# A two-layer graph network: turns of 3456 edges instead of 3584, and a new order around them

### What does this kernel compute?

```python
h = jnp.maximum(_layernorm(x, axis=-1), 0.0)
for r in range(num_rels):                      # 16 relations
    mask = etypes == r
    msg = msg + h_src * mask[:, None].astype(feat.dtype) @ weight[r]
x = x + jax.ops.segment_sum(msg, dst, num_segments=feat.shape[0])
...
h = jnp.maximum(_layernorm(x, axis=-1), 0.0)
rel_weights = jnp.einsum('rb,bio->rio', coeff, basis)     # 32 relations
agg = segment_sum(h[src], receivers * 32 + relation_types)
out = einsum('nri,rio->no', agg, rel_weights) / max(in_degree, 1)[:, None]
x = x + out + h @ self_weight + bias
```

### Which lines change?

Blocks have 3456 edges, so there are 58 turns per layer, with ten gathered tiles in group A and nine in group B; the 1024 sender edges per turn stay. In each turn VectorE copies y of group A directly behind send 3, makes the key one-hot 3 behind send 4, and makes the first slots of group A at the end of the turn before. In layer zero the two subtractions that split h run on GpSimd instead of VectorE (the change calls this layer one, counting from one). Before the loop the sender broadcast goes into another buffer and no longer waits for the plan, ScalarE's offsets and VectorE's first one-hots move ahead of the plan, and TensorE's small matmuls for the plan go ahead of its transposes; the clearing of accT follows the first gathers.

```diff
-    BLK = 3584
+    BLK = 3456
+    TILES = [10, 9]
+    SBEG = sum(TILES) * P
-    UNIT = [(0, 4), (4, 7), (7, 10)]
+    UNIT = [[(0, 4), (4, 7), (7, 10)], [(0, 3), (3, 6), (6, 9)]]
+    HOT = [[(0, 5), (5, 10)], [(0, 5), (5, 9)]]
+    ROWS = [TILES[b] * NW for b in range(2)]
-        srcB = flat[:, 0:SE]
+        srcB = scratch[:, 0:SE].bitcast(i32)
-        offset = flat[:, at:at + SE // 2].bitcast(bf16)
+        offset = scratch[:, SE:SE + SE // 2].bitcast(bf16)
...   # SyncE, before the loop
-                    sp.wait_ge(s_codeT, 1)
-                    sp.wait_ge(s_srows, 1)
+                    sp.wait_ge(s_w1ps, 1)
                 else:
                     sp.wait_ge(s_offset[0], total + 1)
                     sp.sem_inc(s_fetch, 1)
-                total = load_total(sp, l)
-                sp_turn.first()
+                    sp.wait_ge(s_selfps, 1)
...
                 broadcast_senders(0, 0)
+                if l == 0:
+                    sp.wait_ge(s_srows, 1)
+                total = load_total(sp, l)
+                sp_turn.first()
...   # GpSimd
-            nc.gpsimd.memset(accT[:, :], 0.0).then_inc(s_zeroed[0], 1)
+            def remainder(c):
+                pool.wait_ge(s_hi[0], c + 1)
+                nc.gpsimd.tensor_tensor(chunk(h, c), chunk(h, c), chunk(h3, c)[:, :, 0, 0:D], ALU.subtract)\
+                    .then_inc(s_rest[0], 1)
+
+            def lowest(c):
+                pool.wait_ge(s_mid[0], c + 1)
+                nc.gpsimd.tensor_tensor(chunk(h3, c)[:, :, 2, 0:D], chunk(h, c), chunk(h3, c)[:, :, 1, 0:D],
+                                        ALU.subtract).then_inc(s_lo[0], 1)
+
+            for c in range(NCH):
+                remainder(c)
+                if c > 0:
+                    lowest(c - 1)
+            lowest(NCH - 1)
...
-                    gather_group(b, GT)
+                    gather_group(b, TILES[b])
+
+                if l == 0:
+                    nc.gpsimd.memset(accT[:, :], 0.0).then_inc(s_zeroed[0], 1)
...   # ScalarE: sender_offsets(0) goes ahead of the copies of the codes
+                sender_offsets(0)
                 if l == 0:
                     act.wait_ge(s_codeps, 1)
...   # TensorE
-                    for c in range(GT):
-                        u = unit_of[c]
-                        c0, c1 = UNIT[u]
+                    for c in range(TILES[b]):
+                        u = unit_of[b][c]
+                        c0, c1 = UNIT[b][u]
...
-                        nc.tensor.matmul(ps_acc[l], y[:, 0:M[l]], slothot[:, :], start=True, stop=True)\
+                        nc.tensor.matmul(ps_acc[l], y[0:ROWS[b], 0:M[l]], slothot[0:ROWS[b], :], start=True, stop=True)\
...   # VectorE, layernorm: remainder and lowest in layer one alone
-                    if c > 1:
+                    if l == 1 and c > 1:
                         remainder(l, c - 2)
-                    if c > 2:
+                    if l == 1 and c > 2:
                         lowest(l, c - 3)
...   # VectorE, ahead of the plan
+            first_hots(0)
             dve.wait_ge(s_srowps, 1)
...   # VectorE, the turn
+                first_slots(0, 0, 0, 0)
                 with dve.Fori(0, total) as q:
...
                     next_send(3)
+                    take_y(q, 0)
                     next_send(4)
-                    first_slots(q, 0, i, w)
+                    next_key(3)
                     dve.wait_ge(s_hot[l], q * (2 * HOTS) + HOTS)
-                    group_keys(0, ni * 2, nw)
+                    group_keys(l, 0, ni * 2, nw)
                     dve.wait_ge(s_keyw[l], q * 2 + 3)
                     next_hots(0, 0)
-                    take_y(q, 0)
-                    next_key(3)
                     add_group(q, 0, *spans[0])
...
                     add_block(q, w, base)
+                    first_slots(q + 1, 0, ni, nw)
                     dve_turn.go()
```

More of the change, by code:

```diff
@@ L30, in two_layer_gnn_kernel @@
     SE = ST * P
-    assert 2 * GE + SE == BLK
-    LASTS = E - (B - 1) * BLK - 2 * GE
-    assert 0 < LASTS <= SE and B <= 64
+    TILES = [10, 9]
+    SBEG = sum(TILES) * P
+    assert SBEG + SE == BLK and SBEG <= 2 * GE
+    LASTS = E - (B - 1) * BLK - SBEG
+    assert 2 * GE - SBEG <= LASTS <= SE and B <= 64
     NW = 7
@@ L42, in two_layer_gnn_kernel @@
     assert HALVES == [1, 2]
-    UNIT = [(0, 4), (4, 7), (7, 10)]
-    UNITS = len(UNIT)
+    UNIT = [[(0, 4), (4, 7), (7, 10)], [(0, 3), (3, 6), (6, 9)]]
+    UNITS = len(UNIT[0])
     BANKS = [0, 1, 6]
-    assert UNIT[-1][1] == GT and len(BANKS) == UNITS
-    unit_of = [u for u, (c0, c1) in enumerate(UNIT) for c in range(c0, c1)]
+    assert [unit[-1][1] for unit in UNIT] == TILES and len(BANKS) == UNITS
+    unit_of = [[u for u, (c0, c1) in enumerate(unit) for c in range(c0, c1)] for unit in UNIT]
+    HOT = [[(0, 5), (5, 10)], [(0, 5), (5, 9)]]
     HOTS = 2
-    HOTT = GT // HOTS
+    ROWS = [TILES[b] * NW for b in range(2)]
     SN = 36
@@ L192, in two_layer_gnn_kernel @@
         at += 3 * D
-        offset = flat[:, at:at + SE // 2].bitcast(bf16)
-        assert at + SE // 2 <= 5 * SE
+        offset = scratch[:, SE:SE + SE // 2].bitcast(bf16)
+        assert at <= 5 * SE
         nat = [onehot[0:G, 0, :], aggs[0:G, :], onehot[0:G, 1, :],
@@ L238, in two_layer_gnn_kernel @@
         s_issue_act = sem("s_issue_act")
+        s_issue_pe = sem("s_issue_pe")
         s_issue_dve = sem("s_issue_dve")
@@ L428, in _ @@
                 for k, arr in enumerate((src, dst, rel)):
-                    sp.dma_start(swork[r0:r0 + B - 1, k, :], whole_blocks(arr, 2 * GE, BLK)).then_inc(s_sedges, 16)
-                    sp.dma_start(swork[r0 + B - 1:r0 + B, k, 0:LASTS], last_block(arr, 2 * GE, 2 * GE + LASTS))\
+                    sp.dma_start(swork[r0:r0 + B - 1, k, :], whole_blocks(arr, SBEG, BLK)).then_inc(s_sedges, 16)
+                    sp.dma_start(swork[r0 + B - 1:r0 + B, k, 0:LASTS], last_block(arr, SBEG, SBEG + LASTS))\
                       .then_inc(s_sedges, 16)
@@ L572, in gather_group @@
                             in_offset=bass.IndirectOffsetOnAxis(ap=idx[:, b, c:c + 1], axis=0))\
-                            .then_inc(s_gath[l][b][unit_of[c]], 16)
+                            .then_inc(s_gath[l][b][unit_of[b][c]], 16)
                 pool.wait_ge(s_store[l], 16 * NCH)
@@ L697, in _, with sender_offsets @@
                     middle(1, NCH - 1)
+                def sender_offsets(n):
+                    act.wait_ge(s_srcB[l], n * 16 + 16)
+                    nc.scalar.activation(offset, srcB, ACT.Identity, bias=first[:, :]).then_inc(s_offset[l], 1)
+                sender_offsets(0)
                 if l == 0:
@@ L709, in _ @@
                     act.wait_ge(s_srows, 1)
[L712 to L716, removed]
                 total = load_total(act, l)
@@ L721, in take_tiles @@
                 def take_tiles(q, b):
-                    for u, (c0, c1) in enumerate(UNIT):
+                    for u, (c0, c1) in enumerate(UNIT[b]):
                         if u == 0:
@@ L808, in _ @@
             pe.wait_ge(s_code, 1)
+            for a in range(2):
+                last = nc.tensor.matmul(ps_srows[:, a * P:a * P + SP2], sbase[0:SP2, a:a + 1], ident[0:SP2, 0:SP2],
+                                        start=True, stop=True)
+            last.then_inc(s_srowps, 1)
             for j in range(ST):
@@ L815, in _ @@
             last.then_inc(s_codeps, 1)
[L816 to L819, removed]
             pe.wait_ge(s_codeT, 1)
@@ L871, in tiles @@
                             pe.wait_ge(s_agg[l], q * (2 * UNITS) + (b * UNITS + u + 1))
-                        if c % HOTT == 0:
-                            pe.wait_ge(s_hot[l], q * (2 * HOTS) + (b * HOTS + c // HOTT + 1))
+                        for k in range(HOTS):
+                            if c == HOT[b][k][0]:
+                                pe.wait_ge(s_hot[l], q * (2 * HOTS) + (b * HOTS + k + 1))
                         for part in range(3):
@@ L887, in relations @@
                     for r in range(RC):
-                        last = nc.tensor.matmul(ps_y[l], agg[0:MP[l], r, :, :].rearrange("i c n -> i (c n)"),
+                        last = nc.tensor.matmul(ps_y[l][0:ROWS[b], :],
+                                                agg[0:MP[l], r, 0:TILES[b], :].rearrange("i c n -> i (c n)"),
                                                 W[l][:, r, :], start=(r == 0), stop=(r == RC - 1))
@@ L897, in slots @@
                         pe.wait_ge(s_slothot[l], a + q * 2 + (b + 2))
-                        nc.tensor.matmul(ps_acc[l], y[:, 0:M[l]], slothot[:, :], start=True, stop=True)\
+                        if b == 1:
+                            pe.sem_inc(s_issue_pe, 1)
+                        nc.tensor.matmul(ps_acc[l], y[0:ROWS[b], 0:M[l]], slothot[0:ROWS[b], :], start=True, stop=True)\
                             .then_inc(s_span[l], 1)
@@ L1024, in remainder @@
                 dve.wait_ge(s_hi[l], c + 1)
```

(61 more changed lines are left out.)

### What did one profiled run look like?

One profiled execution on the slowest core, in us unless ns is written; L12 is line 12 of the kernel. 1 busy time (PEld: TensorE's weight loads), 2 busy tenths in 40 slices (PEclk: granted clock), 3 DMA queues, 4 the chain that ended last, 5 costly groups with the idle time before them and its releaser, 6 DMA issues.

```text
span 3152.5 us, 110890 instructions
## 1 busy us (share of the span) xinstructions
PE 2749.9 (87%) x38795; PEld 2315.1 (73%) x38796; DVE 2027.1 (64%) x5792; ACT 838.2 (27%) x2138; POOL 2285.5 (72%) x2300
## 2 busy tenths in 40 slices
PE   3099989889988888888868999999999999999998
PEld 3077777777777777777757888888888888888887
DVE  8866665666666666665676666666666666666666
ACT  2022222222222222222232222222222222222222
POOL 5067777777777777777747777777777777777774
PEclk9998998998999999999979999999999999999999
DMA  4022222222222222222212222222222222222222
GB/s 126 9 62 59 60 59 59 60 59 59 60 59 59 59 59 64 61 59 56 58 62 53 58 58 58 59 59 59 59 58 58 59 59 59 59 58 58 59 59 59
DMA packets 94254, 187.17 MB, mean 59 GB/s; under 512 B 40720, under 2 KB 40726, under 8 KB 94080
## 3 DMA queue, kind: packets, MB, share of 16 engines
q0 software_dynamic: 71680, 113.68, 18.2%
q1 hardware_dynamic: 22555, 73.25, 6.9%
HBM read 179.65 MB, written 7.13 MB: 59 GB/s over the span
## 4 chain that ended last, share of the span: by engine, by line
PE 61%; DVE 10%; issue 10%; DVEq 9%; POOL 5%; DMA 4%; ACT 1%; ACTq 0%; SPq 0%; POOLq 0%
PE ps L908 22%; PE ps L924 17%; PE ps L888 8%; PE ps L876 5%; POOL gath L570 5%; PE ps L938 4%; DVEq L379 4%; DMA gath<-table,idx 3%; DVE swork L1273 3%; PE ps L898 2%; PE ps L929 1%; DVE swork L1137 1%; DVE swork L1138 1%; DVEq L361 1%; DVEq L1343 1%
## 5 line engine op out<-in xcount | busy, mean ns | idle before, releaser
L570 POOL DMA_INDIRECT gath<-table,idx x2240 | 2251.9, 1005 | 817.3 <-issue 655.8
L1273 DVE TENSOR_TENSOR swork<-swork,iotaT 128x768 bf16<-128x768 bf16 (+2 forms) x1804 | 819.1, 503 | 452.3 <-PE ps L908 228.4
L908 PE MATMUL ps<-h,swork 128*128 128x192 bf16 x9408 | 966.2, 254 | 1.5 <-DVE swork L1273 1.5
L908 PEld LDWEIGHTS ps<-h,swork 128*128 128x128 bf16 x9408 | 782.9, 100 | 97.0 <-issue 75.3
L924 PE MATMUL ps<-skeyhot,swork 128*64 128x288 bf16 x8064 | 659.2, 292 | 12.2 <-issue 12.2
L736 ACT ACTIVATE swork<-ps 128x192 bf16<-128x192 f32 x896 | 295.8, 330 | 1336.5 <-PE ps L908 1327.8
L876 PE MATMUL ps<-onehot,gath 128*64 128x112 bf16 (+1 forms) x10080 | 403.1, 216 | 161.8 <-DMA gath<-table,idx 112.4
L888 PE MATMUL ps<-W,aggs 65*70 65x65 f32 (+1 forms) x7168 | 512.5, 232 | 3.2
L876 PEld LDWEIGHTS ps<-onehot,gath 128*64 128x64 bf16 (+1 forms) x10080 | 359.8, 112 | 206.9 <-issue 181.4
L1286 DVE TENSOR_SCALAR skeyhot<-siotaK,skeys 128x576 bf16<-128x576 int16 (+1 forms) x902 | 421.3, 472 | 137.2 <-PE ps L924 131.5
L924 PEld LDWEIGHTS ps<-skeyhot,swork 128*64 128x64 bf16 x8064 | 390.9, 109 | 153.0 <-issue 123.1
(11 more groups left out here) (180 smaller groups left out, 917.4 us busy)
## 6 DMA issues: line engine op xcount, KB each, us to landing
swork<-sorted_src SPq DMA_DIRECT2D x114, 512.0 KB
gath<-table,idx POOLq DMA_INDIRECT x2240, 2.5
table<-h SPq DMA_DIRECT2D x10, 495.0 KB, 3.9
out_x<-h SPq DMA_DIRECT2D x5, 280.0 KB
xs<-in_x SPq DMA_DIRECT2D x1, 960.0 KB
onehot<-in_src SPq DMA_DIRECT2D x2, 275.0 KB
aggs<-in_dst SPq DMA_DIRECT2D x2, 275.0 KB
onehot<-in_edge_type SPq DMA_DIRECT2D x2, 275.0 KB
```

The lines of the kernel that those rows point to most:

```text
L570: nc.gpsimd.indirect_dma_start(out=gath[:, b, c, 0:3 * DP], out_offset=None, in_=table[l], in_offset=bass.IndirectOffsetOnAxis(ap=idx[:, b ...
L908: last = nc.tensor.matmul(ps_pick[j % 2], sends[:, j % DEEP, t - c0, :], h3[:, t, :, 0:D], start=(t == c0), stop=(t == c1 - 1))
L1273: piece = nc.vector.tensor_tensor(sends[:, j % DEEP, t0 - c0:t1 - c0, :].rearrange("p t (k e) -> p t k e", e=8), offset[:, j * P:(j + 1) * ...
```

### What were the times without the change?

| | |
|---|---|
| median of 3 runs | 3165.22 us (3153.38 to 3169.33) |
| the profiled execution's own time | 3154.24 us |
| its span in the profile | 3152.5 us |
| mean granted TensorE clock | 0.968 |
| busy: TensorE matmul / weight load | 2749.9 us (87%) / 2315.1 us (73%) |
| busy: VectorE | 2027.1 us (64%) |
| busy: ScalarE | 838.2 us (27%) |
| busy: GpSimd | 2285.5 us (72%) |
| first matmul of gathered tiles, layer zero | at 156.99 us |
| first matmul of gathered tiles, layer one | at 1652.41 us |

### What did the forecast say?

GpSimd's gathers were taken to bound both loops, with TensorE level at 25.0 us in layer one after the change. Savings of 22 (layer zero), 17 (layer one), 7 and 4 us (start) made 50: 3115 us, from 3090 to 3150.

### What happened to the run time?

New time over old: 1.0029, so close to no change.

The changed kernel takes 3168.24 us (median of 20 runs, 3163.04 to 3175.67), the kernel before 3158.24 us (20 runs): a ratio of 1.0029, 95% interval 1.0016 to 1.0043. It is slightly slower.

| us in the profile | before | after | difference |
|---|---|---|---|
| first sort operation on VectorE | 49.20 | 65.12 | +15.9 |
| first matmul of gathered tiles, layer zero | 156.99 | 171.48 | +14.5 |
| from there to the same in layer one | 1495.4 | 1490.6 | -4.8 |
| from there to the end | 1500.1 | 1508.8 | +8.7 |
| mean turn, layer zero / layer one | 25.90 / 26.34 | 25.02 / 25.63 | -0.88 / -0.71 |

A forecast was written before the change was run, and what follows sets the result against it.

The forecast's parts named there:

- The start: Before the loop: about 7 us net less from VectorE and about 4 us from no longer following the plan.
- ten operations of 0.82 us taken off VectorE: Before the loop: VectorE loses these operations, worth about 7 us net.
- the 4 us for the plan: Before the loop: sender broadcast and first one-hots no longer follow the plan, about 4 us less.
- The turn of layer zero: Loop of layer zero, still paced by gathers: 58 x 24.5 against 56 x 25.8, 24 us less, counted as 22.
- The turn of layer one: Loop of layer one: GpSimd and TensorE both at 25.0, so 25.1; 58 x 25.1 against 56 x 26.3, 17 us less.
- TensorE's wait for y: Layer one: TensorE loses its wait for the copy of y, 1.1 us in each turn.
- strongest way to the other side: Layer one: wait for y becomes another equally long; turn near 26.1 us, kernel near 3173 us; slower given chance 0.08.
- GpSimd was given 25.0 us for 19 gathers: Layer one: with one gather less, GpSimd's turn falls from 26.3 to 25.0 us.
- TensorE's own 25.0 us: Layer one: without the wait for y and six matmuls of 0.03 us, TensorE comes to 25.0 us per turn.
- GpSimd without idle time sets the pace: Both loops: GpSimd has no time to spare; 20 gathers make a turn of 25.8 us, in layer one 26.3.

### Why was the prediction wrong?

Forecast were 50 us less. By the medians the kernel takes 10.0 us more, in the two profiled executions 18.4 us more. Of the 68.4 us between forecast and profile 25.5 lie in the start, 17.2 in layer zero and 25.7 in layer one. Three terms failed; the main cause of the measured loss is the start.

**The start: 11 us less forecast, 14.5 us more measured.** The prediction counted ten operations of 0.82 us taken off VectorE, and a plan that is waited for less. It never asked how the rows are loaded. Blocks of 3456 edges make 58 rows, of which 57 are loaded at once, and these loads keep the DMA engines as busy as 3 of 16 would be (a share of 0.19 from 15 to 35 us, where the kernel before, with 55 rows, had 0.72). The sort began at 65.12 us instead of 49.20. With the same rows loaded 48 and 9 at a time the loop began at 153.04 us instead of 171.48, and the kernel took 3153.4 us against 3154.0 of the kernel before. So this is the main cause of the measured loss: without it the change is worth nothing, neither way. The term was too large as well: with the loads mended the start is 4 us shorter than before, not 11. The split of h on GpSimd slows VectorE beside it (one operation took 5.17 us instead of 1.49), and of the 4 us for the plan 1.5 came, for a reason that stays open.

**The turn of layer zero: 24.5 us forecast, 25.02 measured.** The step that failed is that 19 gathers would take 19 twentieths of the time of 20. One gather was saved (0.94 us and 0.30 us of issue), but the 19 left were together 1.32 us longer than 19 of the shortest, the 20 of before 0.98 us. The turn fell by 0.88 us. Two turns more eat that: 58 x 25.02 = 1451 us, 56 x 25.90 = 1450 us. That gathers pace this layer was right: with 18 gathers the turn fell by a further 1.20 us. VectorE's new order, put alone into the kernel before, lengthened its 20 gathers from 0.98 to 1.47 us over the shortest and the turn from 25.90 to 26.37 us. But with 19 gathers the old order didn't shorten them (1.40 us), so the order isn't the whole of it, and narrower key one-hots on VectorE didn't either (1.56 us). In this layer the gathers of the kernel before are the least lengthened of all the arrangements measured with 19 or 20 gathers; why, stays open.

**The turn of layer one: 25.1 us forecast, 25.63 measured.** TensorE's wait for y went, as forecast (59.6 to 0.0 us from 1690 to 3090 us), and in its place the wait ahead of the gathered tiles grew (15.6 to 69.9 us, of which 36.2 are put down to gathers; for 32.5 the profile shows no cause). It is what the prediction named as its strongest way to the other side, that the wait for y only turns into another, with a smaller size: the turn fell by 0.71 us, not by 0.2. Two steps failed. First, the wait for y was priced at its full 1.1 us, although the gathers stood right behind it: with VectorE's new order alone in the kernel before that wait went too, TensorE waited 78.3 us for gathers instead of 0.2, and the turn went from 26.34 to 26.32 us only. Second, GpSimd was given 25.0 us for 19 gathers, and they took longer, together 1.96 us over the shortest, where the 20 of before had 1.42. VectorE's key one-hots are shown to be a cause here: built 36 columns wide they left 0.59 us, TensorE no longer waited for gathers, and the turn was 24.28 us. TensorE's own 25.0 us erred the other way: its work took 24.35 us per turn. TensorE's granted clock, 1.00 before and 0.98 after in this loop, has a smaller part: put at 0.3 us per turn, an estimate from 24.35 us of work at 0.98 and 24.08 us at 1.00 with VectorE's old order put back, where the turn was no shorter (25.73 us). With 58 turns for 56 a turn has to fall by 3.4%, 0.91 us, before anything is won; it fell by 0.71, and 58 such turns take 12 us more than the 56 of before.

One reading was too bold: that GpSimd without idle time sets the pace. With 18 gathers it had no idle time in layer one either, while TensorE waited for gathers 0.5 us from 1690 us to the end. What showed the pace was the engine that waits, and the run with a gather less.

### What carries over to other kernels?

A block size also sets the shape of the loads: look at the number of rows that one DMA moves, and at the share of the DMA engines while it runs, before counting what the blocks save; here 57 rows at once were slow, and the same rows as 48 and 9 were not. When turns get shorter but more, work out first the fall per turn that only pays for the new turns (here 3.4%). And a wait is worth its length only if nothing stands right behind it; to see that, remove the wait alone.

### What did the runs show of the hardware?

With loads of 57 rows the DMA engines were busy to a share of 0.19 from 15 to 35 us, the work of 3 of 16, and moved 78 GB/s; with 55 rows it was 0.72 and 212 GB/s, with 48 and 9 rows 0.94 and 228 GB/s, other transfers included.

The shortest gathers of 128 rows took 0.94 us, with 0.30 us of issue between them; beside a run of VectorE's one-hot builds one took 2.45 us. The Trainium skill says in "SBUF — State Buffer", section "SBUF: two separate sides", that descriptors which GpSimd writes wait while VectorE holds the shared port in a two-port mode. The gathers of layer one, which narrower builds shortened from 1.96 to 0.59 us over the shortest, fit that; in which mode the builds ran no run shows, and in layer zero narrower builds didn't shorten the gathers (1.32 and 1.56 us).

VectorE is held up in turn: a subtraction of 1.49 us took 5.17 us beside GpSimd's subtractions.
